# Distance attention in 64x64 quadrants, token transposes by VectorE and transfers, paired second exponential

**Profiler page.** The page is one execution under the profiler, slowest core; times in us unless marked ns, Lnnn a source line. Parts: engine busy times, 40 slices in busy tenths (PEclk is TensorE's granted clock), DMA queues, the critical chain, the costliest instruction groups (busy, mean ns, idle before and its releaser), DMA issues. The chain is left out here.

```text
span 1777.3 us, 43271 instructions; the slowest of 8 cores (1750.3 to 1777.3 us)
## 1 busy us (share of the span) xinstructions
PE 1632.5 (92%) x18328; PEld 927.7 (52%) x18328; DVE 994.7 (56%) x2814; ACT 950.9 (54%) x1300; POOL 557.8 (31%) x431
## 2 busy tenths in 40 slices
PE   3899999999999899999999999999875889987998
PEld 1566666666666534444444444444363245555997
DVE  5466667776775545555555555555433767524554
ACT  1133334434434387777777777777732056644553
POOL 1033354354354553345436344443101001000000
PEclk9788899999999899999999999999976589988999
DMA  6334323433411100510000000000003333000001
GB/s 175 86 89 100 86 79 91 111 88 88 111 38 61 54 25 25 152 25 13 13 13 13 13 19 13 13 13 7 1 1 72 49 56 56 2 1 12 4 4 27
DMA packets 82445, 84.30 MB, mean 47 GB/s; under 512 B 55868, under 2 KB 58172, under 8 KB 80700
## 3 DMA queue, kind: packets, MB, share of 16 engines
q1 hardware_dynamic: 82248, 81.48, 18.2%
HBM read 59.33 MB, written 22.12 MB: 46 GB/s over the span
## 5 line engine op out<-in xcount | busy, mean ns | idle before, releaser
L1266 ACT ACTIVATE b_e<-b_scores,b_k 128x1024 f32<-128x1024 f32 x256 | 271.2, 1110 | 144.3 <-PE b_scores L1164 144.2
L1274 ACT ACTIVATE b_e<-b_e 128x1024 f32<-128x1024 f32 x256 | 256.0, 1055 | 0.0
L1164 PE MATMUL b_scores<-b_y,b_xt 64*128 64x512 f32 x1024 | 254.5, 615 | 1.6 <-DVE b_y L1333 1.3
L1177 PE MATMUL b_attn<-b_e,b_xn 128*64 128x512 f32 x1024 | 247.9, 605 | 0.0
L1037 POOL TENSOR_TENSOR b_sc<-b_sc,b_minus_half 128x8 f32<-128x8 f32 x64 | 105.3, 1645 | 373.8 <-DVE b_sc L1314 373.8
L1164 PEld LDWEIGHTS b_scores<-b_y,b_xt 64*128 64x128 f32 x1024 | 88.0, 186 | 123.2 <-issue 90.0
L2237 DVE TENSOR_REDUCE c_top<-c_rows 128x1 f32<-128x512 f32 (+3 forms) x192 | 102.1, 554 | 49.8 <-PE c_rows L1892 31.4
L2133 ACT ACTIVATE c_p<-c_keys 128x512 f32<-128x512 f32 (+3 forms) x192 | 89.6, 491 | 68.3 <-PE c_keys L1911 43.1
L1177 PEld LDWEIGHTS b_attn<-b_e,b_xn 128*64 128x64 f32 x1024 | 62.0, 136 | 119.3 <-issue 114.1
L335 PE MATMUL a_front<-a_image,a_kern 128*64 128x512 f32 x384 | 97.9, 647 | 6.9 <-DVE a_kern L719 6.9
L2519 DVE COPY w_filt<-w_made 128x512 f32<-128x512 f32 x64 | 66.7, 1051 | 57.7 <-PE w_made L2447 57.7
(11 more groups left out here) (330 smaller groups left out, 3194.2 us busy)
## 6 DMA issues: line engine op xcount, KB each, us to landing
a_land<-x_cf_dram SPq DMA_DIRECT2D x32, 512.0 KB, 7.5
x_scratch<-a_x1w SPq DMA_DIRECT2D x64, 256.0 KB, 2.0
a_xr<-x_half_dram SPq DMA_DIRECT2D x16, 512.0 KB, 9.1
a_xh<-x_scratch SPq DMA_DIRECT2D x128, 64.0 KB, 2.7
b_x2in<-x_scratch SPq DMA_DIRECT2D x32, 256.0 KB, 2.7
r_m_in<-stu_m_dram SPq DMA_DIRECT2D x4, 1024.0 KB, 13.0
bounce_scratch<-c_parts SPq DMA_DIRECT2D x8, 384.0 KB, 4.3
c_qs<-bounce_scratch SPq DMA_DIRECT2D x24, 128.0 KB, 5.0
```

The source lines that it names most:

```text
L1164: t = pe.matmul(scores[:, kb % 2, h * HT:(h + 1) * HT], xt[h * C:(h + 1) * C, m % 2, kb * P:(kb + 1) * P], y[h * C:(h + 1) * C, m % 2, :], ...
L1177: t = pe.matmul(attn[h * C:(h + 1) * C, m % 2, :], xn[:, m % 3, kb, 0, :], e2[:, kb % 4, h * HT:(h + 1) * HT], start=(kb == 0), stop=(kb = ...
L1266: act.activation(e1[:, kb % 4], scores[:, kb % 2], ACT.Exp, bias=k2[:, m % 2, b, at:at + 1]).then_inc(S["e1"], 1)
L1274: act.activation(e2[:, kb % 4], e1[:, kb % 4], ACT.Exp).then_inc(S["e2"], 1)
```

**Starting point.**

| what | value |
|---|---|
| time, median of 3 | 1760.94 us (1760.27 to 1762.87) |
| the profiled execution | 1777.3 us on its slowest core (1750.3 to 1777.3 us over the cores) |
| TensorE busy | 1632.5 us, 92% |
| VectorE busy | 994.7 us, 56% |
| ScalarE busy | 950.9 us, 54% |
| GpSimd busy | 557.8 us, 31% |
| granted TensorE clock, core 4, 700 to 1360 us | 0.97 |
| granted TensorE clock, core 4, 1360 to 1777 us | 0.88 |

**Computes.**

```python
t = _to_tokens(x)                      # x: (32, 32, 32, 64) -> (32, 1024, 64)
t = t + _L2_attn_ref(_ln_t(t), ...)    # the stage that is changed
t = t + _L2_ffn_ref(_ln_t(t), ...)     # needs W x and its mean and variance over all 32 samples
...
def _L2_attn_ref(inputs, rotation_params, entangle_params, Wq, Wk, Wv):
    Q, K, V = inputs @ rot @ Wq.T, inputs @ ent @ Wk.T, inputs @ Wv.T
    dist2 = sum(Q*Q)[:, :, None] + sum(K*K)[:, None, :] - 2.0 * (Q @ K.T)
    scores = exp(-dist2)
    return softmax(scores, axis=-1) @ V
```

**Patch.** The tokens are turned by one VectorE transpose of 32x32 blocks and 16 transfers from SBUF to SBUF for each sample, in place of TensorE's transposes and VectorE's copy; this orders the tokens differently, so the residual input is loaded a second time in that order. Every matmul of the stage uses a 64x64 part of the array. The weighed sum comes in two halves, in both banks that two samples shared by turns before, and VectorE adds them. The second exponential covers two key blocks in one instruction. GpSimd writes one copy of the normalised tokens and not two.

```diff
+                    turn(m + 2)          # SyncE, at each sample
+        def turn(m):
+            sp.wait_ge(S["turned"], m + 1)
+            if m >= 2:
+                sp.wait_ge(S["s"], (m - 1) * KB)
+            for a in range(4):
+                for b in range(2):
+                    for copy in range(2):
+                        at = copy * C + b * SIDE
+                        sp.dma_start(xt[at:at + SIDE, m % 2, a * QT:(a + 1) * QT], tr[a * SIDE:(a + 1) * SIDE, m % 2, b])\
+                            .then_inc(xt_loaded[m % 2], 16)
+        def load_residual(m):
+            sp.dma_start(x2res[:, m % 2], d["x2"][m].rearrange("q (n c) -> (q n) c", c=C).rearrange("(i p) c -> p i c", p=P))\
+                .then_inc(res_loaded[m % 2], 16)
...
-        def transposes(m):
-            pe.wait_ge(S["xn0"], 2 * m + 2)
-            if m:
-                pe.wait_ge(S["y_ev"], m)
...
-            for n in range(NT):
-                t = pe.transpose(work[:, n // 4, n % 4 * P:(n % 4 + 1) * P],
-                                 xn[:, m % 3, n].rearrange("p r c -> p (r c)"), ident.ap())
+        def quadrants():
+            return [(slice(r * C, (r + 1) * C), slice(c * C, (c + 1) * C), r, c) for r in range(2) for c in range(2)]
         def norm_products(m):
-            pe.wait_ge(S["xt_ev"], m + 1)
+            pe.wait_ge(xt_loaded[m % 2], 16 * TURNS * (m // 2 + 1))
...
             for h in range(2):
-                for j in range(2):
-                    t = pe.matmul(work[:, j, h * QT:(h + 1) * QT], w_z[j * C:(j + 1) * C, :], quarter(m, h, j), start=True, stop=True)
+                for rows, cols, j, c in quadrants():
+                    t = pe.matmul(work[cols, j, h * QT:(h + 1) * QT], w_z[rows, cols], quarter(m, h, j), start=True, stop=True)
         def project(m):
...
-            for q in range(P // SIDE):
-                part = slice(q * SIDE, (q + 1) * SIDE)
-                for b in (1, 0):
-                    rows = slice(b * C, (b + 1) * C)
-                    t = pe.matmul(work[part, b, QT:QT + P], minus[rows, 0:SIDE],
-                                  prod[rows, 1 - b].rearrange("p h (n t) -> p (h n) t", n=2)[:, :, part], start=True, stop=True)
+            for rows, cols, b, h in quadrants():
+                t = pe.matmul(work[cols, b, QT:HT].rearrange("p (n t) -> p t n", n=NT), minus[rows, 1 - b, :], prod[rows, 1 - b, h, :],
+                              start=True, stop=True)
         def score(m, g):
...
-                for h in range(2):
-                    t = pe.matmul(scores[:, kb % 2, h * HT:(h + 1) * HT], xt[h * C:(h + 1) * C, m % 2, kb * P:(kb + 1) * P],
-                                  y[h * C:(h + 1) * C, m % 2, :], start=True, stop=True)
+                for rows, cols, h, c in quadrants():
+                    t = pe.matmul(scores[cols, kb % 2, h * HT:(h + 1) * HT], by_tile(rows, m)[:, kb, cols],
+                                  y[rows, m % 2, :], start=True, stop=True)
         def weigh(m, g):
-            if g == 0 and m >= 2:
-                pe.wait_ge(S["mom_ev"], m - 1)
+            if g == 0 and m:
+                pe.wait_ge(S["ot"], m)
+            pe.wait_ge(S["e2"], m * KB // 2 + g + 1)
             for kb in (2 * g, 2 * g + 1):
-                pe.wait_ge(S["e2"], m * KB + kb + 1)
-                for h in range(2):
-                    t = pe.matmul(attn[h * C:(h + 1) * C, m % 2, :], xn[:, m % 3, kb, 0, :], e2[:, kb % 4, h * HT:(h + 1) * HT],
+                for rows, cols, a, h in quadrants():
+                    t = pe.matmul(attn[cols, a, :], xn[rows, m % 3, kb, :], e2[rows, kb % 4, h * HT:(h + 1) * HT],
                                   start=(kb == 0), stop=(kb == KB - 1))
         def out_values(m):
...
-            for n in (3, 0, 1, 2):
-                out = attn[:, m % 2, n * 2 * CV:(n + 1) * 2 * CV] if n < 3 else work[:, 1, QT:QT + 2 * CV]
-                t = pe.matmul(out, ot[:, n * P:(n + 1) * P], w_v.ap(), start=True, stop=True)
+            for k in range(4):
+                for rows, cols, h, c in quadrants():
+                    t = pe.matmul(work[cols, h, k * CV:(k + 1) * CV], ot[rows, k * P + c * C:k * P + (c + 1) * C], w_v[rows, h * CV:(h + 1) * CV], start=True, stop=True)
         def moments(m):
-            for n in range(NT):
-                t = pe.matmul(attn[n % 2 * C:(n % 2 + 1) * C, m % 2, MOM_AT:MOM_AT + C], u_slot(m)[:, n, :], u_slot(m)[:, n, :],
+            for n in range(0, NT, 2):
+                for rows, cols, a, odd in quadrants():
+                    t = pe.matmul(work[cols, a, MOM_AT:MOM_AT + C], u_slot(m)[rows, n + odd, :], u_slot(m)[rows, n + odd, :],
...
         def main():                      # TensorE
             score(0, 0)
             for m in range(ALL):
                 score(m, 1)
+                weigh(m, 0)
                 if m:
                     out_values(m - 1)
-                weigh(m, 0)
-                if more:
-                    transposes(m + 1)
                 score(m, 2)
+                weigh(m, 1)
                 if more:
                     norm_products(m + 1)
-                weigh(m, 1)
                 score(m, 3)
...
-        def second_exp(m, kb):
-            n = m * KB + kb
-            act.wait_ge(S["e1"], n + 1)
+        def second_exp(m, g):
+            n = m * KB + 2 * g
+            act.wait_ge(S["e1"], n + 2)
...
-            activation(e2[:, kb % 4], e1[:, kb % 4], ACT.Exp)
+            at = slice(g % 2 * 2, g % 2 * 2 + 2)
+            activation(e2[:, at], e1[:, at], ACT.Exp)
...
-        def transposed(m):
-            dve.wait_ge(S["xn_t"], m + 1)
-            dve.tensor_copy(xt[:, m % 2, :], work.ap().rearrange("p j t -> p (j t)")).then_inc(S["xt_ev"], 1)
+        def turned(m):
+            dve.wait_ge(S["xn0"], m + 1)
+            if m >= 2:
+                dve.wait_ge(xt_loaded[m % 2], 16 * TURNS * (m // 2))
+            dve.transpose(tr[:, m % 2].rearrange("p b (t n) -> p b n t", n=NT), xn[:, m % 3].rearrange("p n (b c) -> p b n c", b=2)).then_inc(S["turned"], 1)
         def projected(m):
             dve.wait_ge(S["y"], m + 1)
             for b in range(2):
-                dve.transpose(k2[:, m % 2, b], work[:, b, QT:QT + P])
+                t = dve.transpose(norms[:, b], work[:, b, QT:HT])
...
+            dve.tensor_tensor(k2[:, m % 2], parts[:, 0, :, 0], parts[:, 1, :, 0], ALU.add).then_inc(S["k2"], 1)
         def take_output(m):
             dve.wait_ge(S["av"], (m + 1) * KB)
-            dve.tensor_copy(ot.ap(), attn[:, m % 2]).then_inc(S["ot"], 1)
+            chain.link(dve.tensor_copy(half_sum.ap(), attn[:, 0]))
+            dve.tensor_tensor(ot.ap(), half_sum.ap(), attn[:, 1], ALU.add).then_inc(S["ot"], 1)
         def main():                      # VectorE
             for m in range(ALL):
                 if m:
                     take_output(m - 1)
-                    finish(m - 1)
-                if more:
-                    transposed(m + 1)
+                if m >= 2:
+                    add_moments(m - 2)
                 if m + 2 < ALL:
                     inputs(m + 2)
+                if m:
+                    finish(m - 1)
                 if more:
                     products(m + 1)
                     projected(m + 1)
-                if m:
-                    add_moments(m - 1)
+                if m + 2 < ALL:
+                    turned(m + 2)
```

More of the change, by code:

```diff
@@ L43 @@
 FG = 16
-APART = 2404
+APART = 1236
 NFG = NF // FG
@@ L902, in gauss_attention_programs @@
     SLOTS = 4
-    MOM_AT = 3 * 2 * CV
+    TURNS = 16
+    MOM_AT = HT - C
     def sem(name):
@@ L930, in gauss_attention_programs @@
         x2in = sb("x2in", [P, SLOTS, NT, C])
-        xn = sb("xn", [P, 3, NT, 2, C])
+        x2res = sb("x2res", [P, 2, NT, C])
+        xn = sb("xn", [P, 3, NT, C])
+        tr = sb("tr", [P, 2, 2, NT * SIDE])
         u = sb("u", [P, OWN + 2, NT, C])
@@ L937, in gauss_attention_programs @@
         y = sb("y", [P, 2, HT])
-        k2 = sb("k2", [P, 2, 2, P])
+        norms = sb("norms", [P, 2, NT * SIDE])
+        k2 = sb("k2", [P, 2, NT])
         prod = sb("prod", [P, 2, 2, QT])
@@ L954, in gauss_attention_programs @@
     t3_stored = [sem(f"t3_stored{h}") for h in range(2)]
+    res_loaded = [sem(f"res_loaded{h}") for h in range(2)]
+    xt_loaded = [sem(f"xt_loaded{h}") for h in range(2)]
     ahead_loaded = sem("ahead_loaded")
@@ L973, in u_slot, with by_tile @@
         return u[:, m if m < OWN else OWN + m % 2]
[L975 to L982, removed]
+    def by_tile(rows, m):
+        return xt[rows, m % 2].rearrange("p (q n) -> p n q", n=NT)
     def sync(sp):
@@ L987, in load @@
             sp.dma_start(x2in[:, m % SLOTS], d["x2"][m].rearrange("p (n c) -> p n c", c=C)).then_inc(x2_loaded[m % SLOTS], 16)
+        def load_residual(m):
+            if m < 2:
+                sp.wait_ge(x2_stored[0], 32)
```

(122 more changed lines are left out.)

57 lines of the change are left out of this document (28 added, 29 removed).

**Estimate beforehand.** TensorE's program order was taken to bound the distance attention; 1.3 + 1.3 - 0.9, about 1.7 us a sample, 54 us for 32 samples, gave 1761 - 54 = 1707 us, 8 times in 10 between 1675 and 1748.

**Outcome.** The kernel now needs 0.89% more time.

The changed kernel took 1774.7 to 1777.9 us, beside 1758.1 to 1762.9 us for the kernel before: a ratio of 1.0089, 95% interval 1.0072 to 1.0105, so it is slower by 0.9%, about 16 us.

A forecast was written before the change was run, and what follows sets the result against it.

The forecast's parts named there:

- the transfers, which have most of a sample's time to land, stay off the path: Distance attention: transfers, like VectorE at 11 of 20.5 us, were expected to add nothing to a sample's time.
- TensorE's order: Distance attention: TensorE's program order sets the pace, until ScalarE's 16.0 us a sample are the limit.
- the terms on TensorE: TensorE, per sample: 1.3 us saved by removed transposes, 1.3 by fewer array-form changes, 0.9 us added.
- the changes of the array's form: Between weigh and score steps: 0.15 us each; some eight to ten go a sample, saving 1.2 to 1.5 us.
- Output values: With the moments, on TensorE: twice as many short matmuls, estimated to add 0.5 us a sample.
- The wait for both key blocks and for the two-step sum: Weigh step waiting for both key blocks and VectorE's sum of halves: 0.2 us more, mostly under a score step.
- my 18.8: Distance attention: the forecast time of a sample after the change, 18.8 us, at clock 1.00.
- The rival: Distance attention: denser quadrants lower the clock from 1.00 to 0.88, 21.4 us a sample, about 1788 us; slower given 0.11.

**Why the prediction was wrong.**

**The main cause.** The turned tokens arrive late because one queue issues sixteen transfers in series for each sample, at about 0.67 us each, some 11 us in all (10.4 to 12.1 us on the slowest core). That lies in a ring with the work that must come before: norm products, product, projection, copy, VectorE's transpose, and then the sixteen issues and the last landing. The ring took 20.4 us in the mean, where a sample had taken 20.5 us before, so what TensorE saved became a wait: on the slowest core it was busy for 63 us less, and the norm products waited 88.0 us in 32 waits. With eight of the sixteen issued by GpSimd, and nothing else changed, the kernel took 1701 us in place of 1775 us. With nine transfers for the same data it took 1718 to 1723 us. With sixteen transfers of a quarter of the bytes it still took 1765 to 1769 us, and the queue 11.07 us. It is the number issued in series, not the data.

**The step that failed** is the one that "the transfers, which have most of a sample's time to land, stay off the path". The sum has no term for them at all, neither for a landing (1.9 us measured) nor for the issue of sixteen in series (some 11 us measured), and I did not ask when the transpose that feeds them can start: it comes after the projection of the sample before, in VectorE's order. The Trainium skill, in "DMA: Bandwidth & Descriptors", section "Issuing engines are not separate DMA queues", says that issuing from several engines saves only sequencer time, "which is usually small relative to the DMA itself". For one transfer that agrees here, 0.67 us beside 1.9 us; for sixteen in series it doesn't, and issuing from two engines took 74 us off (1775 to 1701 us).

**Why it is slower and not merely the same.** Two things come on top of the ring. First, the stage starts later. The rows of the first exponential on core 1, before and after (shortest, median and longest ns, then first and last start in us):

```profile
L1266 ACT ACTIVATE b_e<-b_scores,b_k x256: 1106/1114/1133, 601.5 to 1252.2; 128x1024 f32<-128x1024 f32 x128
```

```profile
L1289 ACT ACTIVATE b_e<-b_scores,b_k x256: 1089/1105/1118, 612.0 to 1254.1; 128x1024 f32<-128x1024 f32 x128
```

The first sample's tokens need their sixteen issues too, with nothing to do meanwhile, TensorE sits idle for them 9.4 us (4.5 us with two issuing engines), and the stage begins 10.5 us later. On this core the stage is then 8.6 us shorter (642.1 us beside 650.7 us), and the core ends within 2 us of where it did. The stores of the core's own four samples also went from 8 to 16 transfers in the same queue, ahead of the next tokens (core 0):

```profile
706.67 0.43 SPq L995 DMA_DIRECT2D b_x2res<-x_scratch  x1
707.20 11.48 SPq L1015 DMA_DIRECT2D b_xt<-b_tr  x16
718.73 10.13 SPq L1004 DMA_DIRECT2D t_scratch<-b_t  x16
...
730.07 11.02 SPq L1015 DMA_DIRECT2D b_xt<-b_tr  x16
```

These samples are 22.9 us apart and not 20.

Second, the cores differ now. Before, the stage took 650.7 us on every core to within 0.1 us, at clock 1.00; after, it took 637.5 to 655.9 us at clock 0.94 to 0.96, and the slowest core is what is measured: on it the stage begins 9.4 us later and is 5.2 us longer than before. The clock falls after a wait. TensorE on core 1 in an early sample:

```profile
626.26 1.99 PE L1162 MATMUL b_work<-b_xt,b_w_z 64*64 64x256 f32 x16 [4.21 <-DMA b_xt<-b_tr]
628.02 3.47 PE L1186 MATMUL b_scores<-b_y,b_xt 64*64 64x512 f32 x16
631.32 0.60 PE L1169 MATMUL b_work<-b_xt,b_w_y 64*64 64x256 f32 x8
...
647.46 1.09 PE L1162 MATMUL b_work<-b_xt,b_w_z 64*64 64x256 f32 x16 [1.79 <-DMA b_xt<-b_tr]
648.37 1.90 PE L1186 MATMUL b_scores<-b_y,b_xt 64*64 64x512 f32 x16
650.09 0.61 PE L1169 MATMUL b_work<-b_xt,b_w_y 64*64 64x256 f32 x8
```

After 4.21 us idle the score step took 3.47 us, and in the next sample, after 1.79 us, it took 1.90 us; the granted clock of the slow stretch was 0.54, close to the lower of TensorE's two levels, 1.2 GHz. The page "TensorE: Matmul & The Clock Gate" of the Trainium skill, section "HAM oscillation — how this bites in real kernels", describes this pattern, a wait for a transfer after which matmuls start at half rate; the trace agrees. Not every wait here was followed by a fall: on the slowest core one of 3.1 us stood before a score step of 1.90 us.

This slow stretch lies in the ring: from the start of the norm products to the start of the projection (L1162 to L1169) it is 5.06 us in the first of these samples and 2.63 us in the second. Summed over 31 samples, what goes beyond 2.63 us is 18 us on the core with the shortest stage (637.5 us; the score step took over 2.2 us in 10 samples) and 30 and 32 us on the two with the longest (655.9 and 654.9 us; 17 and 18 samples). So the low clock, which the queue's waits bring about, lengthens the ring in turn, and the cores differ by how often that happened. How much of the 16 us would come back at full clock no run isolates: with 1.7 us of spare matmuls a sample in the wait, the clock rose to 0.98 on one die, where 4 or 5 samples of a core were still slow in this way (10 to 18 without the added matmuls) and the stage took 638 to 641 us, and not on the other, and the kernel took 1776 us.

**What held.** TensorE's order did set the pace before, and the terms on TensorE have their size or more:

- Dropping the changes of the array's form, put at 0.15 us each, gave that size. All in 64x64, a weigh step and the step after it start 1.72 us apart (before: 1.87 us), a score step and the weigh step 1.77 us (before: 1.92 us).
- Output values took 0.5 us in place of 1.1 us, which fits 65 columns in four parts at once being half the streaming. I had booked them, with the moments, as a loss of 0.5 us; that was mis-sized.
- The wait for both key blocks and for the two-step sum cost nothing in steady state: over the whole run of the slowest core the weigh matmuls had 1.1 us of idle time before them.
- With the transposes back on TensorE, the output values back in their old place ahead of the first weigh step, and the rest of the change kept, the kernel took 1730 us, at 19.64 us a sample and clock 1.00. Less the transposes' 1.89 us, that is 17.8 us, a us below my 18.8. The run with two issuing engines comes to the same on its quickest core: a stage of 566 us beside 650.7 us, 17.8 us a sample by that ratio (586 us and 18.5 us on the slowest).

So the forecast of 1707 us is near the 1701 us of the run with two issuing engines partly by luck: its stage was 64 to 85 us shorter than before, not 54, and a later start (by up to 8 us) and the lower clock of one die took some of that back. The range left out the case in which the transfers stay on the path.

**The rival** that I named, a lower clock from denser work, with the clock at 0.88 and 1788 us, did not come true: the clock of the stage was 0.94 to 0.96, and it fell where TensorE waited, not where it was denser. A drop in dense work did show in the run with two issuing engines, in the last section.

**What to carry to other kernels.**

Where a change replaces compute by transfers, cost the issue of each as well as the landing: number a sample times issue time, as a row of the queue's timeline, and place it in the ring that runs from the instruction that frees the transfers' source to the one that waits for them. If that ring is near the present period, every saving elsewhere becomes a wait; fewer transfers, or a second engine that issues, is the remedy to try first. Then look at the first pass of the stage, where nothing hides the ring.

**What the runs showed of the hardware that I had not expected.**

- SyncE's queue issued transfers of 32 partitions in 0.6 to 0.7 us each whether they held 8 or 32 KB (11.07 us for sixteen of 8 KB, 10.74 and 11.04 us for sixteen of 32 KB); GpSimd issued the same ones in 0.50 us each.
- A VectorE copy of 128x1024 from PSUM took 1.22 us into contiguous places and 2.03 us where each element went 32 bytes from the last.
- With TensorE busy throughout, the clock of one die fell in the run with two issuing engines. Two windows of its core 5: the stretch and its length, the busy us of TensorE, its weight loads, VectorE, ScalarE and GpSimd, then the clock:

```profile
1059.00:1069.00 10.00, 10.00 (x136) 4.32 (x132) 6.28 (x28) 8.58 (x7) 4.91 (x9) 0.81 0.22 54
1072.00:1080.00 8.00, 8.00 (x92) 3.54 (x88) 3.69 (x6) 6.60 (x7) 6.65 (x6) 1.00 0.05 11
```

At 0.81 a weigh step took 2.29 us, at 1.00 it took 1.90 us; the cores of that die ended at 1683.6 to 1699.5 us, those of the other at 1675.6 to 1683.5 us. Nothing idle stood before it, so this isn't the fall after a wait.
